# Attention block, first two bodies: order of weight pieces, input tile, softmax chain and landing buffers

**Profiler page.** How to read it: one execution, slowest core, us unless ns; L and a number is a source line. 1 busy time by engine, 2 the same in 40 slices (tenths; PEclk the granted TensorE clock), 3 DMA queues, 4 the chain that set the end, 5 groups by cost and what they waited for, 6 DMA issues and landing times. The chain is left out here.

```text
span 2345.9 us, 62386 instructions
## 1 busy us (share of the span) xinstructions
PE 2239.2 (95%) x21760; PEld 2113.3 (90%) x21760; DVE 1597.1 (68%) x3586; ACT 1137.4 (48%) x2748; POOL 638.7 (27%) x868
## 2 busy tenths in 40 slices
PE   4999999999999999999999995799999999999995
PEld 4999999999999999999999995688889888988884
DVE  5766766766766766767766764577777777777774
ACT  4555555555555555555555553334334333433342
POOL 0212212212212212212212111144444434444443
PEclk7999999999999999999999998799999999999997
DMA  5111111111111111111111102223222322322221
GB/s 182 36 36 35 41 36 35 41 36 35 41 37 36 39 41 37 35 42 35 35 42 35 35 29 76 72 69 96 76 75 82 92 76 75 89 82 76 75 85 56
DMA packets 118086, 133.88 MB, mean 57 GB/s; under 512 B 36128, under 2 KB 114336, under 8 KB 117792
## 3 DMA queue, kind: packets, MB, share of 16 engines
q1 hardware_dynamic: 118048, 133.39, 19.6%
HBM read 70.43 MB, written 25.17 MB: 41 GB/s over the span
## 5 line engine op out<-in xcount | busy, mean ns | idle before, releaser
L1130 PE MATMUL g_banks<-g_w_hi,g_hT_hi 128*128 128x384 f32 x1152 | 405.7, 352 | 13.0 <-issue 11.6
L1130 PE MATMUL g_banks<-g_w_lo,g_hT_hi 128*128 128x384 f32 x1152 | 391.3, 340 | 0.0
L1130 PE MATMUL g_banks<-g_w_hi,g_hT_lo 128*128 128x384 f32 x1152 | 390.9, 339 | 0.0
L748 DVE SCALAR_TENSOR_TENSOR gate<-tanh,half 128x256 f32<-128x256 f32 x384 | 162.9, 424 | 331.1 <-ACT tanh L576 329.2
L337 PE MATMUL hidden<-x1T_hi,w_hi 128*128 128x256 f32 x1152 | 338.8, 294 | 2.1 <-DVE x1T_lo L740 2.1
L574 ACT ACTIVATE half<-hidden,col 128x256 f32<-128x256 f32 x384 | 183.1, 477 | 306.5 <-PE hidden L337 303.1
L337 PE MATMUL hidden<-x1T_hi,w_lo 128*128 128x256 f32 x1152 | 324.1, 281 | 0.0
L337 PE MATMUL hidden<-x1T_lo,w_hi 128*128 128x256 f32 x1152 | 322.1, 280 | 0.0
L851 POOL TENSOR_SCALAR power<-power 128x2 f32<-128x2 f32 x64 | 14.2, 222 | 1055.9 <-ACT squares L562 1055.9
L470 PE MATMUL y<-w_hi,h_lo 128*128 128x384 f32 x768 | 259.3, 338 | 0.0
L470 PE MATMUL y<-w_hi,h_hi 128*128 128x384 f32 x768 | 258.9, 337 | 0.0
(11 more groups left out here) (142 smaller groups left out, 5255.5 us busy)
## 6 DMA issues: line engine op xcount, KB each, us to landing
g_acc<-g_itself SPq DMA_DIRECT2D x256, 96.0 KB, 2.1
xT_in<-in_xT SPq DMA_DIRECT2D x32, 384.0 KB, 3.1
x_in<-in_x SPq DMA_DIRECT2D x32, 384.0 KB, 3.0
scratch<-scratch SPq DMA_DIRECT2D x128, 96.0 KB, 2.1
mid<-normed SPq DMA_DIRECT2D x32, 384.0 KB, 2.7
g_m_in<-mid SPq DMA_DIRECT2D x32, 384.0 KB, 3.3
g_m_res<-mid SPq DMA_DIRECT2D x32, 384.0 KB, 3.7
out<-g_result SPq DMA_DIRECT2D x32, 384.0 KB, 2.5
```

The source lines that it names most:

```text
L748: dve.scalar_tensor_tensor(out=gate[:, c % 2, :], in0=tanh[:, c % 2, :], scalar=1.0, in1=half[:, c % 2, :], op0=ALU.add, op1=ALU.mult).the ...
L1130: mm = pe.matmul(banks[:, 3 + n % 3, 0:D], x[:, k, t * P:(t + 1) * P], w[:, r + k, :], start=(q == 0), stop=(q == len(terms) - 1))
```

**Timings so far.**

| | before |
|---|---|
| median of 3 runs | 2344.55 us (2342.95 to 2346.47) |
| profiled execution, own time | 2347.73 us |
| its span in the trace | 2345.9 us |
| PE busy, whole span | 2239.2 us (95%) |
| DVE, ACT, POOL busy, whole span | 1597.1, 1137.4, 638.7 us |
| 28.5 to 46.0 us: PE, DVE, ACT busy; granted clock | 5.07, 15.65, 10.71 us of 17.5; 0.54 |
| 49.0 to 64.5 us (start of body 1): PE busy; granted clock | 15.50 us of 15.5; 0.85 |
| 64.5 to 76.0 us (body 1): PE, DVE, ACT busy | 11.43, 11.01, 7.58 us of 11.5 |
| 140 to 160 us (a later body): PE, DVE busy | 19.73, 17.76 us of 20 |
| moved by the DMA engines in 0 to 10, 10 to 20, 20 to 30 us | 237, 227, 241 GB/s |

**Task.**

```python
# x: (128 graphs, 64 nodes, 384), adj: (128, 64, 64), float32
def L0(x, bias, ...):                       # attention block
    q, k, v = split_heads(x @ wq + bq), split_heads(x @ wk + bk), split_heads(x @ wv + bv)   # 8 heads of 48
    attn = softmax(einsum('bhqd,bhkd->bhqk', q, k) * 48**-0.5 + bias[:, None])
    x = rmsnorm(x + merge(einsum('bhij,bhjd->bhid', attn, v)) @ wo + bo, alpha1, gamma1)
    ff = silu(x @ w1 + b1) @ w2 + b2         # 384 -> 1536 -> 384
    return rmsnorm(x + ff, alpha2, gamma2)
x = layernorm(x + L0(x, adj, ...))           # attention_block, result in mid
x = layernorm(x + L1(x, adj, ...))           # graph_block, two graph layers, reads mid
```

**Patch.** The input tile of step 0 is loaded, rounded and split between weight pieces 1 and 2, not after piece 5, and PE waits for the pieces of each matrix instead of for all six. The loads of `rows`, `x_in` and pieces 6 to 11 are issued earlier. Six landing buffers serve the late pieces: the four of before, and two in the buffer that holds `tanh`, `half` and `gate`. In body 0 the softmax chain of DVE and the steps of ACT stand in direct order, with the splitting of late pieces put around them. Pieces 12 to 17 (W2) are split in body 1 by DVE, and 14 to 17 rounded there by ACT; PE waits for W2 piece by piece. In body 1 `add_gamma` and `start_res2` on POOL wait until the pieces have left their buffers. Some semaphores are merged, in the graph block too, with the same order of work.

```diff
-late_stage = [... for b in (res2, x_gamma, normed, squares)]
+big = [b[:, :, :] for b in (squares, res2, x_gamma, normed)]
+landing = dict(zip(range(PIECES_FIRST, PIECES_ALL),
+                   (big[0], ffn0, ffn1, *big[1:], ffn0, ffn1, *big[1:], big[1])))
 # SP
-for n in range(PIECES_FIRST): sp.dma_start(piece(n), ...)
-sp.wait_ge(consts, 3)
-load_xT(0)
+def load_pieces(first, end):
+    for n in range(first, end):
+        if n >= PIECES_UP:
+            sp.wait_ge(w_left, {12: 8, 13: 9, 14: 10, 15: 11, 16: 12, 17: 15}[n])
+        sp.dma_start(piece(n), ...).then_inc(piece_in[n], 16)
+load_pieces(0, 2)
+load_xT(0)
+load_pieces(2, PIECES_FIRST)
+sp.dma_start(row[:, :, :], rows).then_inc(row_in, 16)
 ...
+if f is not None and e is None: load_pieces(PIECES_ALL - 1, PIECES_ALL)
+if a is not None and (f is None or e is not None): load_x(a)
+if f is None and a is not None: load_pieces(PIECES_FIRST, PIECES_UP)
 ...  # swap_values
+if a is not None and f is not None and e is None: load_x(a)
 ...
-    for m in range(late, PIECES_LATE): load_late(m)
+    load_pieces(PIECES_UP, PIECES_ALL - 1)
 # PE
-pe.wait_ge(w_left, PIECES_FIRST)
+# body 0: queries wait for w_left 2, keys for 3, values for 5
+# body 1: output for 6, hidden_chunk 0 for 12, down(c) for 13 + c // 2
 # ACT
+round_pieces(0, 2)
 round_xT(0)
+round_pieces(2, PIECES_FIRST)
+act.wait_ge(w_left, PIECES_FIRST)
 # ACT, body 0 after copy_keys
-round_xT(n); then for c in range(FC): round_late(c), with exps, copy_probT, round_heads at c = 1, 2, 6, 7, 9, 10
+round_pieces(PIECES_FIRST, 9)
+round_xT(n)
+round_pieces(9, 10)
+exps(a, 0); exps(a, 1)
+round_pieces(10, 11)
+copy_probT(a, 0); copy_probT(a, 1)
+round_pieces(11, 12)
+round_heads(a, 0); round_heads(a, 1)
+round_pieces(12, 14)
 # ACT, body 1: round_pieces(14, 15) before round_x1T, (15, 16) before the chunks, (16, 17), (17, 18) at c = 6, 7
 # DVE
+left_pieces(0, 2)
 left_xT(0)
+left_pieces(2, PIECES_FIRST)
 # DVE, body 0
 copy_values(a, 0)
+left_pieces(PIECES_FIRST, PIECES_FIRST + 1)
 copy_values(a, 1)
+left_pieces(PIECES_FIRST + 1, PIECES_FIRST + 2)
 bias_scores(a, 0); softmax_peak(a, 0); bias_scores(a, 1); softmax_shift(a, 0); softmax_peak(a, 1)
-for c in range(FC): left_late(c), with softmax_shift(1), sum(0), scale(0), sum(1), scale(1) at c = 0..4,
-                    left_xT(n) at 9, left_heads at 10, 11
+softmax_shift(a, 1)
+for t in range(TILES): softmax_sum(a, t); softmax_scale(a, t)
+left_pieces(PIECES_FIRST + 2, 11)
+for t in range(TILES): left_heads(a, t)
+left_xT(n)
+left_pieces(11, 12)
 # DVE, body 1: left_pieces 12 and 13 after add_output 0 and 1, 14 before copy_values(0), 15, 16, 17 at c = 2, 7, 8
 # POOL, body 1
+pool.wait_ge(w_left, 16)
 add_gamma(f)
+pool.wait_ge(w_left, PIECES_ALL)
 start_res2(f)
```

More of the change, by code:

```diff
@@ L106, in pipeline, with attention_block @@
     body(STEPS + 1, None, None, STEPS - 1, None)
-def attention_block(nc, x, xT, adj, weights, cols, rows, ident, mid, scratch, next_weights, next_in):
+def attention_block(nc, x, xT, adj, weights, cols, rows, ident, mid, scratch, next_weights, next_in, passed_pe, passed_dve, passed_pool):
     ctx = ExitStack()
@@ L166, in attention_block @@
         x1T_lo = sb("x1T_lo", [P, KC, STEP], F32R)
-        tanh = sb("tanh", [P, 2, STEP])
-        half = sb("half", [P, 2, STEP])
-        gate = sb("gate", [P, 2, STEP])
+        ffn = sb("ffn", [P, 3, 2, STEP])
+        tanh, half, gate = (ffn[:, n, :, :] for n in range(3))
+        ffn0, ffn1 = (ffn[:, :, :, :].rearrange("p a b n -> p (a b n)")[:, n * 2 * D:(n + 1) * 2 * D]
+                      .rearrange("p (r d) -> p r d", d=D) for n in range(2))
         h_hi = sb("h_hi", [P, DEPTH, STEP], F32R)
@@ L180, in attention_block @@
         K_BANK = (3, 0, 1)
-        late_stage = [b[:, :, :].rearrange("p t d -> p (t d)") for b in (res2, x_gamma, normed, squares)]
-        late = len(late_stage)
+        big = [b[:, :, :] for b in (squares, res2, x_gamma, normed)]
+        landing = dict(zip(range(PIECES_FIRST, PIECES_ALL),
+                           (big[0], ffn0, ffn1, *big[1:], ffn0, ffn1, *big[1:], big[1])))
         def piece(n):
[L187 to L191, removed]
+            if n < PIECES_FIRST:
+                return scratch[:, n * 2 * D:(n + 1) * 2 * D].rearrange("p (r d) -> p r d", d=D)
+            return landing[n]
+        piece_in = [sem(f"piece_in{n}") for n in range(PIECES_ALL)]
         const_in, row_in, consts = sem("const_in"), sem("row_in"), sem("consts")
         w_rounded, w_left = sem("w_rounded"), sem("w_left")
-        passed_pe, passed_dve, passed_pool = sem("passed_pe"), sem("passed_dve"), sem("passed_pool")
         x_loaded = sig("x_loaded", 1, 16)
@@ L270, in load_near, with load_x @@
                     .then_inc(near_loaded.sem, 16)
+            def load_x(a):
+                sp.wait_ge(x_gamma_done.sem, x_gamma_done.upto(a - 1))
+                sp.wait_ge(consts, 3)
+                sp.dma_start(x_in[:, :, :], x.rearrange("(s t p) d -> s p t d", t=TILES, p=P)[a]).then_inc(x_loaded.sem, 16)
             def swap_values(a, t):
@@ L277, in swap_values @@
                         .then_inc(v_swapped[t].sem, 16)
-            for n in range(PIECES_FIRST):
-                sp.dma_start(piece(n), weights[:, n * 2 * D:(n + 1) * 2 * D]).then_inc(first_in[n], 16)
-            sp.wait_ge(consts, 3)
-            load_xT(0)
[L284 to L288, removed]
+            def load_pieces(first, end):
+                for n in range(first, end):
+                    if n >= PIECES_UP:
+                        sp.wait_ge(w_left, {12: 8, 13: 9, 14: 10, 15: 11, 16: 12, 17: 15}[n])
+                    sp.dma_start(piece(n), weights[:, n * 2 * D:(n + 1) * 2 * D].rearrange("p (r d) -> p r d", d=D))\
+                        .then_inc(piece_in[n], 16)
+            load_pieces(0, 2)
+            load_xT(0)
+            load_pieces(2, PIECES_FIRST)
+            sp.dma_start(row[:, :, :], rows).then_inc(row_in, 16)
             def body(i, a, f, e, n):
@@ L294, in body @@
                     load_xT(n)
+                if f is not None and e is None:
+                    load_pieces(PIECES_ALL - 1, PIECES_ALL)
+                if a is not None and (f is None or e is not None):
+                    load_x(a)
                 if f is None and a is not None:
[L296 to L303, removed]
+                    load_pieces(PIECES_FIRST, PIECES_UP)
                 if a is not None:
@@ L306, in body @@
                         swap_values(a, t)
+                if a is not None and f is not None and e is None:
+                    load_x(a)
                 if e is not None:
@@ L318, in body @@
                 if f is None and a is not None:
-                    for m in range(late, PIECES_LATE):
-                        load_late(m)
+                    load_pieces(PIECES_UP, PIECES_ALL - 1)
             pipeline(sp, body)
@@ L350, in token_major, with output @@
                                rows_of(w), range(KC))
-            def output(f):
+            def output(f, e):
+                if e is None:
+                    pe.wait_ge(w_left, PIECES_FIRST)
                 pe.wait_ge(c_rounded.sem, c_rounded.upto(f))
@@ L358, in queries @@
             def queries(a, f):
+                if f is None:
+                    pe.wait_ge(w_left, 2)
                 pe.wait_ge(xT_left.sem, xT_left.upto(a))
@@ L368, in keys @@
                     pe.wait_ge(o_added.sem, o_added.upto(f, 1))
+                else:
+                    pe.wait_ge(w_left, 3)
                 for m in range(KC):
@@ L374, in keys, with values @@
                     qk_chunk(WK, m, K_BANK[m]).then_inc(k_ready.sem, 1)
-            def values(a, t):
+            def values(a, f, t):
+                if f is None:
+                    pe.wait_ge(w_left, 5)
                 if t == 0:
@@ L449, in contexts, with hidden_chunk @@
                         mm.then_inc(c_ready.sem if last else c_half.sem, 1)
-            def hidden_chunk(f, c):
+            def hidden_chunk(f, c, e):
                 if c == 0:
-                    pe.wait_ge(w_left, PIECES_FIRST + PIECES_LATE)
+                    if e is None:
+                        pe.wait_ge(w_left, PIECES_UP)
                     pe.wait_ge(x1T_rounded.sem, x1T_rounded.upto(f))
@@ L459, in hidden_chunk, with down @@
                         (lambda k: x1T_hi[:, k, :], lambda k: x1T_lo[:, k, :]), range(KC)).then_inc(h_ready.sem, 1)
-            def down(f, c, a):
+            def down(f, c, e, a):
+                if e is None and c % 2 == 0:
+                    pe.wait_ge(w_left, PIECES_UP + c // 2 + 1)
                 pe.wait_ge(h_rounded.sem, h_rounded.upto(f, c))
@@ L475, in body @@
                 if f is not None:
-                    output(f)
+                    output(f, e)
                 if a is not None:
@@ L479, in body @@
                     keys(a, f)
-                    values(a, 0)
+                    values(a, f, 0)
                 if f is not None:
```

(82 more changed lines are left out.)

26 lines of the change are left out of this document (11 added, 15 removed).

**Predicted.** The prediction took PE (95% busy) to bound the kernel, the change touching only its holes in bodies 0 and 1. 2344.55 - 11.5 (output(0) earlier) + 1.0 (body 1) = 2334.0 us, 8 times in 10 between 2330.0 and 2339.0.

**Effect.** New time over old: 0.9948, so faster.

| | before | after |
|---|---|---|
| median | 2344.55 us (2342.95 to 2347.54, 5 runs) | 2333.32 us (2331.49 to 2334.49, 5 runs) |
| ratio | | 0.9948, 95% interval 0.9937 to 0.9959 |
| profiled execution, own time | 2347.73 us | 2333.5 us |
| its span | 2345.9 us | 2331.7 us |
| PE busy, whole span | 2239.2 us | 2239.0 us |

The account below looks back on a forecast made before the run.

Parts of the forecast that it names:

- The start: Body 0: with the input third in the queue, the first matmul starts at 9.6 us, 4.8 us earlier.
- The softmax: DVE in body 0: first bias near 24.1 us, then 6.6 us instead of 11.0, ending at 30.7, a gain of 7.8.
- Behind the softmax: Body 0: 1.0 us gained at copying the transposed probabilities, 2.7 of PE's 4.7 us wait for the split contexts.
- Body 1: Cost of six splits and four roundings there, most in idle time of DVE, and POOL's moved work: 1 us.
- split at c = 2: A split in body 1 that falls where DVE is 11.0 of 11.5 us busy; part of the 1 us cost.
- The strongest way to no gain: First bias waits for pieces 6 and 7, eating 4.8 us; body 1's splits and roundings are exposed, 9.1 us: 2347.0 us.
- The sum: Whole kernel: output(0) starts 11.5 us earlier, body 1 costs 1.0 us, the rest is unchanged: 2334.0 us.

**Why the prediction was right.**

The main cause of the measured 11.2 us is the order in which DVE and ACT take their work in body 0: weight pieces that no matmul needed yet stood in front of the input tile and between the steps of the softmax and of the contexts, on which PE was waiting. In the changed kernel the old start put back cost 4.2 us at the output projection of step 0, output(0), and the kernel took 2336.96 us and not 2333.32. Weight pieces put back between the steps of the softmax cost 3.2 us there (2336.95 us). Pieces put back around the contexts cost 2.3 us (2336.60 us, beside 2345.54 for the kernel before in that comparison). Together they are 9.7 of the 12.8 us by which output(0) came earlier. Another 2.0 us are what six landing buffers alone took off two waits of PE in the old order, and 0.9 us is a faster pace of the same matmuls up to the scores, which no change of order explains. PE is busy for 2239 us in both kernels.

- **The start.** The prediction had the first matmul at 9.6 us, 4.8 earlier, from pieces that land every 1.14 us and one rounding and one subtraction. It started at 10.39, 4.0 earlier: the rounding of the input began at 8.30 us and not at 7.7, and the subtraction behind it at 9.17. The forecast took the input as third in an unbroken queue. SP issued two pieces by 2.93 us but the input only at 4.45: its load waits for DVE's first three memsets, the longest of which ran from 2.98 to 4.32 us. No run took this wait out, so that it made the 0.6 us is not shown. That the gain passes through to the end was tested: the new start alone in the old kernel gave 2340.90 us, 3.8 less than the 2344.74 beside it. The term was 0.8 us too large.
- **The softmax.** Predicted 6.6 us from the first bias to the end of the second scale instead of 11.0, ending at 30.7. Measured 7.04 us, ending at 30.08. The forecast counted nine operations of 0.6 to 0.7 us and two reciprocals; there are ten (bias, peak, shift, sum and scale, each for two tiles), and the term was 0.4 us too small. The first bias came at 23.04 and not at 24.1. The first matmul was 0.8 us later than forecast, the two splits ahead of the bias cost 0.5 us and not 1.4, and PE needed 11.1 us from its first matmul to the scores and not 12.1 as before. This last 0.9 us is luck, as far as the traces show: nothing in the forecast stands for it. So the chain's end came 0.6 us earlier than forecast by errors that partly met.
- **Behind the softmax.** Predicted 1.0 us from the copy of the probabilities and 2.7 from the contexts' remainders. The waits of PE for them went from 1.8 to 0.8 and from 4.67 to 1.28 us, so 1.0 and 3.4. The first had the right size, but its reason, that the copy no longer stands behind a rounding, is not the only one that gives it: with six landing buffers and the old order this wait was also 0.8 us, because ACT was no longer late with its roundings. The second term was 0.7 us too small. Six buffers alone took 1.1 us off it (4.67 to 3.58 us), for before ACT had waited 1.14 us for a piece to land there, and the order the other 2.3.
- **Body 1.** Predicted cost 1.0 us, from a split at c = 2 where DVE is nearly full and from POOL's moved work. From the transposes of `res1` to the next output projection 33.64 us passed, and 32.39 before: 1.25 us. Of this, 1.16 were lost by the next landmark behind a single wait of PE. The cost was POOL's part: `add_gamma` ran at 60.16 us beside a DVE operation that took 2.33 us and not 0.69, and PE waited 0.94 us. With `add_gamma` moved later this wait was gone, though the split at c = 2 stayed; another operation of POOL then met another of DVE, which took 2.05 us and not 0.41, and PE waited 1.17 us there. With two of the six splits taken out of body 1 the stretch stayed at 33.63 us. So the price was right and its two parts were not equal: the splits of body 1 showed no cost, the overlap with POOL did. Counted from output(0) the cost was 1.0 us, for from there to these transposes, at half clock at first, 13.19 us passed and not 13.45.
- **The strongest way to no gain** had the first bias wait for pieces 6 and 7 as they land, and all of body 1's splits exposed, for 2347.0 us. Piece 6 was rounded at 19.45 us (near 20 was predicted), after 0.50 us of ACT waiting for it, but its remainder on DVE stood behind the first values and was ready before PE was done with the second. What the two splits cost the first bias was 0.5 us. Put back, the old start cost 4.2 us, so nothing of the start had been swallowed.
- **The sum.** Output(0) was predicted 11.5 us earlier and came 12.8 earlier; at output(1) the prediction had 10.5 and the trace 11.8. The time is 2333.3 us, 0.7 under the forecast. The 1.3 us between forecast and trace are the end of the softmax chain (0.6 us earlier) and the contexts' remainders (0.7); without the 0.9 us of PE's pace the trace would lie within 0.4 us of the forecast. At the end of the attention block 11.5 us of the 11.8 are left. That the time came still closer is partly chance, since executions of one kernel scatter by 3 us or more (2342.95 to 2347.54 before).

That the six landing buffers were the main cause is out: alone they gave 2343.09 us, ratio 0.9994 (0.9984 to 1.0004). They have a share all the same, the 2.0 us of waits above; in that run a collision of DVE with POOL took 1.5 us back. Earlier transfers alone were not tested. With them and the six buffers in place, the three old orders still cost 9.7 us, so they are not enough by themselves. Whether the new order needs them was not tested either.

**What to carry to other kernels.**

In a prologue, ask for each operation on a helper engine whether the matrix engine needs its result now. Preparation of weights that are used later belongs into the gaps in which the helper waits anyway, behind the chain and not in turns with it, even if its total is unchanged: four splits of 0.87 us in the chain cost 3.2 us of waiting here. Before work is moved to a body that is nearly full, look where the operations of POOL will lie then: one collision with DVE cost 0.9 us here, where six splits showed no cost, and at another collision PE did not wait at all. When two traces are compared, measure each stage from where it begins: 0.8 of the 4.0 us between two output projections here had arisen before the first change.

**What the runs showed of the hardware.**

- A DVE operation that starts just after a POOL operation on SBUF data waits for its end. The normalisation of 128x512 took 2.33 us instead of 0.69 beside a POOL operation of 1.85 us that started 0.07 us earlier: 62.01 us is the end of POOL's, 62.56 that of DVE's, 0.55 behind it. The shift of the softmax took 2.20 us instead of 0.68 and `h_lo` 2.05 instead of 0.41 in the same way. The page "SBUF — State Buffer" of the Trainium skill (SBUF: two separate sides) says that the two engines share a pair of ports as a lock that the first keeps for its whole instruction. By that rule DVE has to stand still until POOL ends, and the trace agrees. All of these DVE operations read SBUF alone. One that also reads PSUM was not held up: the remainder of the transposed `res1` took 0.96 us at 64.12 us in the kernel before, inside a POOL operation from 63.38 to 65.22 us, and 0.96 us without POOL in the changed kernel.
- After a pause the granted clock of TensorE was 0.50 for a time that depended on more than the last work and the last pause in front of it. With contexts of 2.84 us and a pause of 1.28 us in both, output(0) ran 4.4 us at 0.51 in the changed kernel and at 1.00 in the one with the softmax in turns; the difference was 2.0 us at output(1). With pieces put back around the contexts, and a pause of 3.58 us, the granted clock was 0.50 for the first 4.4 us and 0.81 for the next 4.2. These are single executions. A comparison of two orders by a few microseconds should be made up to the restart and behind it.
- Between 10 and 20 us the transfers were not at their limit in the old order. In that stretch of the changed kernel (PE, PEld, DVE, ACT and POOL busy, granted clock, share of the DMA engines, GB/s):

```profile
10.00:20.00 10.00, 9.61 (x64) 9.61 (x65) 4.90 (x7) 6.26 (x12) 1.32 (x1) 1.00 1.03 404
```

The engines moved 404 GB/s here, where the kernel before had 227: SP issued nothing from 6 us until it had seen the first split input, at 14.19 us. In the first 10 us the two do not differ (230 and 237 GB/s), and there ACT did wait for the early pieces as they landed.
